# A gated attention and spiking feed-forward block: the end of the pipeline written out by hand

### What does this kernel compute?

```python
# x, ctx: (32, 128, 128) f32
def attention(q, k, v):                       # q = layernorm(x), k = v = ctx
    z = einsum('bhqd,bhkd->bhqk', qh, kh) / sqrt(8)
    z = where(tril, z, -inf)
    attn = softmax(z, axis=-2)
    return (attn @ vh, heads joined) @ Wc.T + bc

def ffn(x):
    h = square(relu(x @ W_fc.T))              # 128 -> 512
    y = h @ W_proj.T                          # 512 -> 128
    # five steps: mem = 0.9 mem + y - (mem > 1);  spike = mem > 1
    return spikes.sum(0) / 5

x = x + tanh(g_xattn) * attention(layernorm(x), ctx, ctx)
x = x + tanh(g_ffn) * ffn(layernorm(x))
```

### What does the change do?

The slot loop ends after 31 slots (MAIN = B - 1), and what follows is written out for each engine. The last four sequences are one pair (P14 = 14) and two single sequences (S30, S31); pair 13 (P13) is also finished there. Pair 14 is turned and expanded through m_ps and f_ps. The single sequences use banks of s_ps, free after the last exponentials. ScalarE squares one part of pair 13 and most of the single sequences, and scales their drive. VectorE writes one 0/1 tensor for each level in bf16, and TensorE adds the five up with identity matmuls. The outputs of the last two sequences are stored apart. In slots 2 and 3 TensorE runs three matmuls on zeros ahead of each of the four score groups.

```diff
-LAST = B + 5
+MAIN = B - 1
+P13, P14 = NG - 3, NG - 2
+S30, S31 = B - 2, B - 1
...
 # SyncE
+            for f in range(P13 - 1, P14 + 1):
+                store(f)
+            for i, s in enumerate((S30, S31)):
+                sp.wait_ge(result_ready, P14 + 2 + i)
+                sp.dma_start(out_tok[:, s, :], seq(s)).then_inc(stored, 16)
...
 # ScalarE
+            exps(2 * S31)
+            exps(2 * S31 + 1)
+            rectify(P13, 1)
+            act.wait_ge(relu_ready, 2 * P13 + 2)
+            act.wait_ge(proj_done, 2 * P13)
+            act.activation(hidden[:, 1, :], relu[:, 1, :], ACT.Square).then_inc(hidden_by_act, 1)
+            act.wait_ge(fc_done, 2 * P14 + 1)
+            act.wait_ge(hidden_ready, 2 * P13 + 1)
+            act.activation(relu[:, 0, :], m_ps[:], ACT.Relu).then_inc(relu_ready, 1)
+            act.wait_ge(fc_done, 2 * P14 + 2)
+            act.wait_ge(hidden_by_act, 1)
+            act.activation(relu[:, 1, :], f_ps[:], ACT.Relu).then_inc(relu_ready, 1)
+            for i in range(G):
+                act.wait_ge(last_fc_done, i + 1)
+                act.activation(last_relu[:, i, :], s_ps[:, 2 * i + 1, :], ACT.Relu).then_inc(last_relu_ready, 1)
+                act.wait_ge(last_relu_ready, i + 1)
+                c = slice(0, FF // 2 if i else FF)
+                act.activation(last_hidden[:, i, c], last_relu[:, i, c], ACT.Square).then_inc(hidden_by_act, 1)
+            for i in range(G):
+                act.wait_ge(last_proj_done, i + 1)
+                act.wait_ge(last_inv_ready, i + 1)
+                act.activation(last_current[:, 2 + i, 0, :], s_ps[:, 2 * i, T:T + D], ACT.Copy,
+                               scale=inv_var2[:, 3, i:i + 1]).then_inc(last_current_ready, 1)
...
 # GpSimd
+            add_bias(S31)
+            weigh_v(S31)
+            pool.wait_ge(relu_ready, 2 * P14 + 1)
+            pool.wait_ge(proj_done, 2 * P13 + 1)
+            pool.tensor_tensor(hidden[:, 0, :], relu[:, 0, :], relu[:, 0, :], ALU.mult).then_inc(hidden_ready, 1)
+            pool.wait_ge(relu_ready, 2 * P14 + 2)
+            pool.wait_ge(proj_done, 2 * P13 + 2)
+            pool.tensor_tensor(hidden[:, 1, :], relu[:, 1, :], relu[:, 1, :], ALU.mult).then_inc(hidden_ready, 1)
+            pool.wait_ge(last_relu_ready, 2)
+            c = slice(FF // 2, FF)
+            pool.tensor_tensor(last_hidden[:, 1, c], last_relu[:, 1, c], last_relu[:, 1, c], ALU.mult)\
+                .then_inc(hidden_ready, 1)
...
 # TensorE
+            def fill(s):
+                if 2 <= s < 4:
+                    pe.wait_ge(wfc_ready, 1)
+                    idle(f_ps[:], 3)
...
+                fill(s)
+                scores(2 * s + 2)
...
+                fill(s)
+                scores(2 * s + 3)
...
+            def expand_into(ps, f, part):
+                for i in range(2):
+                    c = part * 2 + i
+                    m = pe.matmul(ps[:, i * G * T:(i + 1) * G * T], wfc_c[:, c * 128:(c + 1) * 128], x2_t[:, f % 2, :],
+                                  start=True, stop=True)
+                m.then_inc(fc_done, 1)
+
+            def contract_half(f, part):
+                for i in range(G):
+                    for n in range(2):
+                        m = pe.matmul(spike_ps[:, i * D:(i + 1) * D], hidden[:, part, (n * G + i) * T:(n * G + i + 1) * T],
+                                      wproj[:, part * 2 + n, :], start=(part == 0 and i == 0 and n == 0),
+                                      stop=(part == 1 and n == 1), skip_group_check=True)
+                m.then_inc(proj_done, 1)
+
+            def turn_last(i):
+                pe.wait_ge(x2_ready, S30 + i + 1)
+                pe.wait_ge(exp_done, 2 * S31 + 1 + i)
+                pe.transpose(s_ps[:, 2 * i, 0:T], seq(S30 + i), ident[:]).then_inc(last_turned, 1)
+
+            def expand_last(i):
+                pe.wait_ge(last_t_ready, i + 1)
+                for c in range(4):
+                    m = pe.matmul(s_ps[:, 2 * i + 1, c * T:(c + 1) * T], wfc_c[:, c * 128:(c + 1) * 128], last_t[:, i, :],
+                                  start=True, stop=True)
+                m.then_inc(last_fc_done, 1)
+
+            def contract_last(i):
+                for c in range(4):
+                    if c == 0:
+                        pe.wait_ge(hidden_by_act, 2 + i)
+                    if c == 2 and i == 1:
+                        pe.wait_ge(hidden_ready, 2 * P14 + 2)
+                    m = pe.matmul(s_ps[:, 2 * i, T:T + D], last_hidden[:, i, c * T:(c + 1) * T], wproj[:, c, :],
+                                  start=(c == 0), stop=(c == 3))
+                m.then_inc(last_proj_done, 1)
+
+            def count_spikes(ps, i, n):
+                pe.wait_ge(spikes_ready, i + 1)
+                for j in range(STEPS):
+                    m = pe.matmul(ps, ident_bf[:], spikes[:, i, j, 0:n, :], start=(j == 0), stop=(j == STEPS - 1))
+                m.then_inc(spikes_counted, 1)
+
+            attend(S30)
+            pe.wait_ge(x2_ready, 2 * P14 + 2)
+            pe.wait_ge(v_ready, NPG)
+            for i in range(G):
+                m = pe.transpose(m_ps[:, i * T:(i + 1) * T], seq(2 * P14 + i), ident[:])
+            m.then_inc(x2_turned, 1)
+            expand(P13, 1)
+            mix_heads(S30)
+            pe.wait_ge(x2_t_ready, P14 + 1)
+            expand_into(m_ps, P14, 0)
+            pe.wait_ge(current_ready, P13)
+            pe.wait_ge(hidden_ready, 2 * P13 + 1)
+            contract_half(P13, 0)
+            turn_last(0)
+            pe.wait_ge(relu_ready, 2 * P13 + 2)
+            expand_into(f_ps, P14, 1)
+            pe.wait_ge(hidden_by_act, 1)
+            contract_half(P13, 1)
+            expand_last(0)
+            attend(S31)
+            mix_heads(S31)
+            turn_last(1)
+            pe.wait_ge(current_ready, P13 + 1)
+            pe.wait_ge(hidden_ready, 2 * P14)
+            contract_half(P14, 0)
+            expand_last(1)
+            pe.wait_ge(hidden_ready, 2 * P14 + 1)
+            contract_half(P14, 1)
+            contract_last(0)
+            pe.wait_ge(relu_ready, 2 * P14 + 1)
+            count_spikes(m_ps[:, 0:G * D], 0, G)
+            contract_last(1)
+            pe.wait_ge(relu_ready, 2 * P14 + 2)
+            count_spikes(f_ps[:, 0:G * D], 1, G)
+            count_spikes(s_ps[:, 1, 0:D], 2, 1)
+            count_spikes(s_ps[:, 3, 0:D], 3, 1)
...
 # VectorE
+            def last_t_of(i):
+                dve.wait_ge(last_turned, i + 1)
+                dve.tensor_copy(last_t[:, i, :], s_ps[:, 2 * i, 0:T]).then_inc(last_t_ready, 1)
+
+            def inv_var2_last(i):
+                dve.wait_ge(moments2_ready, S30 + i + 1)
+                dve.tensor_scalar(var_eps2[:, i:i + 1], moments2[:, 3, i, 1:2], EPS, None, ALU.add)\
+                    .then_inc(last_var_ready, 1)
+                dve.wait_ge(last_var_ready, i + 1)
+                dve.reciprocal(inv_var2[:, 3, i:i + 1], var_eps2[:, i:i + 1]).then_inc(last_inv_ready, 1)
+
+            def current_pair(f):
+                dve.wait_ge(proj_done, 2 * f + 2)
+                dve.wait_ge(inv_var2_ready, f + 1)
+                dve.tensor_tensor(last_current[:, f - P13, :, :], spike_ps.rearrange("p (b d) -> p b d", b=G),
+                                  inv_var2[:, f % 4, :].unsqueeze(2).to_broadcast([T, G, D]), ALU.mult)\
+                    .then_inc(current_ready, 1)
+
+            def spikes_pair(f):
+
+                dve.wait_ge(current_ready, f + 1)
+                for j in range(STEPS):
+                    m = dve.tensor_scalar(spikes[:, f - P13, j, :, :], last_current[:, f - P13, :, :], LEVELS[j], None,
+                                          ALU.is_gt)
+                m.then_inc(spikes_ready, 1)
+
+            def result_pair(f, ps):
+                dve.wait_ge(spikes_counted, f - P13 + 1)
+                xs = x_all[:, f * G:(f + 1) * G, :]
+                dve.scalar_tensor_tensor(out=xs, in0=ps.rearrange("p (b d) -> p b d", b=G), scalar=spike_gain[:], in1=xs,
+                                         op0=ALU.mult, op1=ALU.add).then_inc(result_ready, 1)
+
+            def spikes_last(i):
+                dve.wait_ge(last_current_ready, i + 1)
+                for j in range(STEPS):
+                    m = dve.tensor_scalar(spikes[:, 2 + i, j, 0, :], last_current[:, 2 + i, 0, :], LEVELS[j], None,
+                                          ALU.is_gt)
+                m.then_inc(spikes_ready, 1)
+
+            def result_last(i):
+                dve.wait_ge(spikes_counted, 3 + i)
+                xs = seq(S30 + i)
+                dve.scalar_tensor_tensor(out=xs, in0=s_ps[:, 2 * i + 1, 0:D], scalar=spike_gain[:], in1=xs,
+                                         op0=ALU.mult, op1=ALU.add).then_inc(result_ready, 1)
+
+            attn_t_of(S30)
+            dve.wait_ge(x2_turned, P14 + 1)
+            dve.wait_ge(fc_done, 2 * P14 - 2)
```

(106 more changed lines are left out.)

### What does the profiler show before the change?

The page is one execution under the profiler, slowest core; times in us unless marked ns, Lnnn a source line. Parts: engine busy times, 40 slices in busy tenths (PEclk is TensorE's granted clock), DMA queues, the critical chain, the costliest instruction groups (busy, mean ns, idle before and its releaser), DMA issues. The chain is left out here.

```text
span 235.8 us, 8387 instructions
## 1 busy us (share of the span) xinstructions
PE 213.1 (90%) x2995; PEld 148.0 (63%) x2996; DVE 192.6 (82%) x568; ACT 188.2 (80%) x1064; POOL 111.0 (47%) x230
## 2 busy tenths in 40 slices
PE   7998879899999999999999999999999988888680
PEld 3455546567666776667766766767666856567570
DVE  5597966766799998999899998999798877677865
ACT  3198999999898989898998989898989999894120
POOL 4573362366443743375445844274334444443330
PEclk9999999999999999999999999999999999999887
DMA  5992100010001000010001000100001000000001
GB/s 156 311 333 97 47 4 0 4 45 3 3 3 67 5 26 0 25 49 22 6 25 45 11 20 0 57 17 25 0 25 46 26 3 24 3 4 22 24 22 44
DMA packets 8649, 9.71 MB, mean 41 GB/s; under 512 B 928, under 2 KB 6432, under 8 KB 8480
## 3 DMA queue, kind: packets, MB, share of 16 engines
q1 hardware_dynamic: 8464, 8.98, 12.1%
q10 hardware_dynamic: 144, 0.20, 0.2%
HBM read 5.11 MB, written 2.10 MB: 31 GB/s over the span
## 5 line engine op out<-in xcount | busy, mean ns | idle before, releaser
L325 ACT ACTIVATE probs<-s_ps,neg_max 128x128 f32<-128x128 f32 (+1 forms) x512 | 165.6, 384 | 1.6 <-DVE neg_max L704 1.4
L325 ACT ACTIVATION_READ_ACCUMULATOR probs<-s_ps,neg_max 128x1 f32 x512 | 128.1, 251 | 0.0
L702 DVE TENSOR_REDUCE neg_max<-s_ps 128x4 f32<-128x512 f32 x64 | 44.2, 690 | 22.3 <-PE s_ps L524 21.2
L524 PE MATMUL s_ps<-q_apart,k_all 32*64 32x256 f32 (+1 forms) x1024 | 56.3, 334 | 0.0
L417 POOL TENSOR_TENSOR inv_sum<-inv_row,head_here 128x32 f32<-128x32 f32 x32 | 7.7, 240 | 92.7 <-DVE inv_row L711 92.7
L524 PEld LDWEIGHTS s_ps<-q_apart,k_all 32*64 32x64 f32 x1024 | 32.6, 131 | 21.9 <-issue 13.7
L333 ACT ACTIVATE relu<-f_ps 128x512 f32<-128x512 f32 x32 | 19.1, 598 | 29.1 <-PE f_ps L569 29.1
L582 PE MATMUL n_ps<-late_sb,hidden 128*128 128x128 f32 x256 | 37.5, 291 | 0.8 <-POOL hidden L434 0.7
L434 POOL TENSOR_TENSOR hidden<-relu 128x512 f32<-128x512 f32 x32 | 33.6, 1050 | 8.2 <-ACT relu L333 8.2
L582 PEld LDWEIGHTS n_ps<-late_sb,hidden 128*128 128x128 f32 x256 | 32.2, 195 | 6.1 <-issue 4.5
L569 PE MATMUL f_ps<-x_t,wfc_c 128*128 128x256 f32 x128 | 35.3, 400 | 0.0
(11 more groups left out here) (97 smaller groups left out, 220.4 us busy)
## 6 DMA issues: line engine op xcount, KB each, us to landing
out<-x_all SPq DMA_DIRECT2D x16, 128.0 KB, 1.8
q_apart<-q_full SPq DMA_DIRECT2D x28, 64.0 KB, 1.9
ctx_all<-in_ctxT SPq DMA_DIRECT2D x1, 1536.0 KB, 16.0
late_sb<-in_w_late SPq DMA_DIRECT2D x1, 576.0 KB, 8.3
ctx_all<-in_ctxT SPq DMA_DIRECT2D x2, 256.0 KB, 5.2
x_all<-in_x SPq DMA_DIRECT2D x1, 256.0 KB, 7.1
qkv_sb<-in_w_qkv ACTq DMA_DIRECT2D x1, 193.0 KB, 2.9
x_all<-in_x SPq DMA_DIRECT2D x1, 192.0 KB, 3.8
```

The costliest lines, as they stand in the source:

```text
L325: e = act.activation(probs[s % 2][:, start:start + w], src, ACT.Exp, bias=neg_max[:, s % 2, c:c + 1], accum_out=row_sum[:, s % 2, c:c + 1])
L524: m = pe.matmul(dst[:, 2:4, 0:HALF] if high else dst[:, 0:2, :], keys, q_apart[rows, g % QRING, j:SHARE:2, at + high * HALF:at + T], start ...
L702: dve.tensor_reduce(neg_max[:, s % 2, p * 4:p * 4 + 4].rearrange("p (b j) -> p b j", b=UNIT), blocks[:, :, 0:2, :], AX_X, ALU.max, negate= ...
```

### How long did it take before?

| | us |
|---|---|
| median of three runs | 238.25 |
| the profiled execution's own time | 238.25 |
| its span in the trace | 235.8 |
| TensorE busy (matmul) | 213.1 (90%) |
| VectorE busy | 192.6 (82%) |
| ScalarE busy | 188.2 (80%) |
| GpSimd busy | 111.0 (47%) |
| mean granted TensorE clock | 0.986 |

### What was expected?

The prediction took the end behind the last exponentials, 19.5 us plus 2.3 for the last store, as a chain through all engines. 238.25 - 4.3 + 0.4 = about 234.3, with shorter comparisons 233.9 us; range 231.6 to 236.4.

### Did it help?

Run time went down by 1.7%.

| | before | after |
|---|---|---|
| median, us (12 executions each) | 242.98 | 233.16 |
| lowest to highest, us | 236.28 to 246.24 | 231.29 to 236.41 |
| profiled execution's own time | 238.25 | 232.73 |
| its span | 235.8 | 230.8 |
| mean granted TensorE clock in it | 0.986 | 0.998 |

The ratio of after to before is 0.9825, with a 95% interval of 0.9757 to 0.9893. That ratio leaves out executions over 1.5% above their kernel's fastest, 8 of the 12 of before (241.86 us and more) and one of after. By it the new kernel is faster, but whether by more than 2% is not clear. Over all executions the medians are 9.8 us apart, 4.0%.

What follows compares the result with a forecast made beforehand.

Steps and rivals of the forecast that it cites:

- a price: Zero matmuls, mostly fitting into TensorE's waits for the exponentials, such as 0.82 us before a mask load: 0.4 us charged.
- The level of before: Whole kernel before: the forecast's sum starts from 238.25 us, with a span of 235.8 us.
- The saving at the end: Behind the last exponentials: last output at about 229.2 us instead of 233.5, 4.3 us earlier.
- the layout: End of the kernel: TensorE's new order with old durations, last attend at about 218.7 us, last output at about 229.2.
- Pair pieces of TensorE: Ahead of the last attend: four pair pieces, about 1.0 us for each expand or contract, plus one single-sequence expand.
- the last turn and copy: End, behind attend, turn, mix and residual: transpose and copy take 1.0 us.
- two pair contracts and an expand: End, behind the transpose and copy: two pair contracts and the expand of the last sequence take 3.0 us.
- attend to residual: End, from the last attend at about 218.7 us: attend, turn, mix and residual take 2.2 us.
- scaling, comparisons, sum and output of the last sequence: Last piece of the end: scaling, comparisons, spike sum and output take 1.8 us.
- banks and order: End: stages get banks of their own instead of sharing one, so TensorE can run them nearly back to back.
- the count: End: old last pair's count runs alone, four of five steps in 1.80 us; comparisons without waits may shorten it a little.
- The named risk: End: last attend behind everything else and a lower clock in crowded TensorE order give back all gain, at about 238.5 us.

### Why the prediction met the time but not the change

**Two causes, one foreseen.** The forecast was 233.9 us and the kernel takes 233.16, but the forecast change was 4.35 us and the medians differ by 9.8. That the time was met is luck: the forecast started 4.7 us below the median of before (238.25 against 242.98), and it left out a gain of about that size. The main cause of the 9.8 us, by the medians, is TensorE's granted clock early in the kernel (the share of its full speed that the chip allows it), which the zero matmuls keep up. The kernel before, with the zeros put in and nothing else, went from a median of 244.49 to 236.16 us on the same chip; the new kernel with only the zeros taken out had a median of 237.48 us there. The second cause is the end: from the last softmax read to the last output it takes 13.75 us instead of 18.12 at full clock, 4.37 less. With the long executions of both kernels left out the ratio is 0.9825 (0.9757 to 0.9893), an estimated 4.1 us of the 237 us that the others of before take, about what the end saves. In medians, which mix executions with and without a fall of the clock, the two do not simply add up: put in first, the zeros are worth 8.3 us and the new end 7.0 (244.49 to 237.48); put in second, to the new kernel's 233.16 of another session, the zeros are worth 4.3 us and the end 3.0. The zeros are ahead both times, by 1.3 us, which is little for so few executions.

**The step that failed: the zeros were given a price and no worth.** The forecast charged 0.4 us for twelve zero matmuls in slots 2 and 3 and counted nothing for them. They cost nothing that the traces show: across all four score groups that they stand ahead of it is 12.85 us with them (25.60 to 38.45) and 12.85 us without (24.96 to 37.81), since TensorE waits there for the exponentials anyway. What they do is keep the clock. Without them TensorE is busy 3.55 us of the 5 from 25 to 30 us, and 4 of 6 executions took over 5 us longer than the other two; in the one traced, the granted clock was at 0.50 (the 1.2 GHz level) from 30 to 50 us and the stretch lost 5.7 us. With them TensorE is busy 4.7 to 5.0 us of 5 there, and in all five traces the clock is at 1.00 from 30 us to the last softmax read. The Trainium skill, page "TensorE: Matmul & The Clock Gate", section "A second HAM failure mode: psum-queue depth-cycling", tells of a bf16 kernel that cycles through PSUM banks, in which "the PE micro-idles between MM groups frequently enough that HAM oscillates" (HAM is its name for what sets the clock). This case agrees in part: the fall stands right behind two short waits, of 0.63 and 0.82 us, but it is one fall and no oscillation, and in the first trace of before the same two waits passed at a clock of 1.00.

**The level of before was read from the wrong number.** Three times were at hand, 237.19, 238.25 and 245.26 us, and the trace was of the middle one, with a full clock up to 220 us. The forecast took 238.25 as the kernel's time and did not ask what 245.26 was. In 12 executions 8 lay at 241.86 us or more. A trace of a long one, 244.51 us, has the clock at 0.59 from 20 to 25 us and at 0.50 from 35 to 45 us, and its last softmax read ends 6.9 us late, while its end takes 19.46 us, as good as the 19.51 us of the first trace. There were signs of this: a spread of 3% over three runs of one kernel, and a TensorE that waits five times, 4.0 us in all, for the exponentials from 20 to 46 us, where the diff puts zero matmuls.

**The saving at the end was met by luck.** The forecast laid the new end out piece by piece at full-speed durations, 15.2 us from the last softmax read to the last output, and set that against the 19.5 us of the old one: 4.3 us earlier. The new end takes 13.75 us, so the layout was 1.45 us too long. But the 19.5 us were too long by about as much: they held a fall of the clock to 0.77 and 0.80 from 220 to 228 us, behind a 2.25 us wait of TensorE, and at full clock the old end takes 18.12 us. The two errors cancel, and 4.3 stands beside 4.37; against the trace of before itself the saving is 5.76 us. Two terms of the layout were too long. Pair pieces of TensorE, taken as 1.0 us each, follow each other at 0.86 to 0.90, so the last attend started 3.85 us behind the last softmax read instead of 4.7. And the last turn and copy (1.0 us) with two pair contracts and an expand (3.0 us) were added up to 4.0 us, but took 2.91, since the first contract starts 0.16 us behind the turn and ahead of the copy. Two terms were too short: attend to residual, taken as 2.2 us, took 2.37, and scaling, comparisons, sum and output of the last sequence, taken as 1.8, took 2.1.

**Where the 4.37 us lie.** With the spikes counted on VectorE again the end takes 16.13 us: 2.38 us belong to comparisons that no longer wait for each other, with the adding up moved to TensorE. With both expands of pair 14 in one bank it takes 14.98: 1.23 us, one wait of TensorE for a relu. With all squares on GpSimd it takes 14.41: 0.66 us. Each part was undone by itself and traced once, and that the three add up is not shown. The forecast named banks and order first and the count as a detail; the largest single part is the count.

**The named risk did not come.** The forecast feared that the last attend, now behind everything else, and a lower clock in the crowded TensorE order would give back all of the gain. The last attend does start 2.9 us later than before (218.47 against 215.58 us), but the crowded TensorE keeps its clock, 1.00 from 220 to 228 us, instead of losing it.

**What stays open.** The new kernel still spreads from 231.29 to 236.41 us. In three traces, each of the new kernel with one part of its end undone, the mean clock of five-microsecond windows was 0.61 to 0.87 from 20 to 30 us. This fall shows at the end of a wait of 1.39 to 2.34 us for the DMA that spreads q, or up to 2 us behind it, and it is over before the first zeros. From the group of scores behind that wait to the fifth or sixth group after it, these traces took 1.6, 1.6 and 2.7 us longer than the new kernel's own. So the zeros do not reach it. In the new kernel's own trace, at 232.73 us, the clock was at 1.00 there, behind such a wait of 1.62 us. What decides between the two was not tried, nor were zeros ahead of that wait.

### What carries over to other kernels?

When a few runs of one kernel lie 3% apart, look at the granted clock in the stretches in which TensorE is thinly busy before taking their median as its time. Filler matmuls put where TensorE waits anyway can be free and worth as much as a rewritten stage: here they cost nothing visible and took the median of before down by 8.3 us, where the new end without them took it down by 7.0. At the end of a pipeline, look for chains of short dependent instructions on one engine: independent comparisons whose results another engine adds up halved the time from one count to the next (2.06 to 1.02 us), and were worth more (2.38 us) than banks (1.23) or faster squares (0.66). And before setting a laid-out stage against a measured one, see that both are at the same clock.

### What was unexpected of the hardware?

In the trace without the zeros the clock fell to half although TensorE had not waited longer than 0.82 us in the 5 us before, and it stayed at 0.50 from 30 to 50 us with TensorE busy 5.00 us of every 5. In another execution the same waits passed at full clock. While the clock is at half, TensorE, which at full clock had gaps in this stretch (busy 3.92 and 4.29 us of 5 from 30 to 40 us in the first trace of before), has none left and sets the pace; the 5.7 us lost are not won back, and the last softmax read ends 5.8 us later than in that trace.
